# A recommendation model: VectorE's subtractions of two SBUF operands in the prologue, done in pieces of 256 columns

**Profile.** How to read it: one execution, slowest core, us unless ns; L and a number is a source line. 1 busy time by engine, 2 the same in 40 slices (tenths; PEclk the granted TensorE clock), 3 DMA queues, 4 the chain that set the end, 5 groups by cost and what they waited for, 6 DMA issues and landing times.

```text
span 569.4 us, 8684 instructions
## 1 busy us (share of the span) xinstructions
PE 523.2 (92%) x3192; PEld 443.2 (78%) x3192; DVE 265.7 (47%) x522; ACT 229.1 (40%) x504; POOL 402.6 (71%) x423
## 2 busy tenths in 40 slices
PE   1997789999999999999898999999898989989896
PEld 0785678888888889888787878788787869778785
DVE  3985764445353535344342535244343534344442
ACT  4464573524352535352432425343342425334241
POOL 6777777777777777777777777777777777777200
PEclk9998899999999999999998999999999999999999
DMA  7754743333333333333333333333333334333100
GB/s 175 221 154 87 187 94 52 54 54 51 56 50 52 54 51 53 52 52 53 52 55 51 51 53 53 54 53 51 53 53 52 52 53 52 53 52 55 24 1 1
DMA packets 16926, 36.67 MB, mean 64 GB/s; under 512 B 7792, under 2 KB 8048, under 8 KB 16912
## 3 DMA queue, kind: packets, MB, share of 16 engines
q0 software_dynamic: 13312, 27.29, 29.8%
q1 hardware_dynamic: 3504, 9.20, 5.5%
q10 hardware_dynamic: 96, 0.00, 0.0%
HBM read 36.46 MB, written 0.01 MB: 64 GB/s over the span
## 4 chain that ended last, share of the span: by engine, by line
PE 52%; POOL 27%; issue 10%; DMA 4%; DVE 3%; ACT 2%; SPq 1%; ACTq 0%; DVEq 0%
POOL ring L354 27%; PE banks L770 17%; PE banks L711 13%; PE banks L635 7%; PE banks L746 4%; PE turned L645 4%; PE banks L720 3%; DMA ring<-tables,rows 3%; PE banks L751 2%; PE banks L729 1%; DMA staged<-bot_w 1%; DVE h L563 1%; SPq L316 0%; DVE w_top L521 0%; ACT vecs L413 0%
## 5 line engine op out<-in xcount | busy, mean ns | idle before, releaser
L354 POOL DMA_INDIRECT ring<-tables,rows x416 | 401.5, 965 | 128.3 <-issue 123.4
L770 PE MATMUL banks<-w_top,z 128*128 128x512 f32 x768 | 196.7, 402 | 3.1 <-DVE w_top L521 1.6
L770 PEld LDWEIGHTS banks<-w_top,z 128*128 128x128 f32 x768 | 139.3, 189 | 33.4 <-ACT z L450 3.7
L711 PEld LDWEIGHTS banks<-vecs 128*123 128x123 f32 x1024 | 115.5, 191 | 5.1 <-issue 4.1
L711 PE MATMUL banks<-vecs 128*123 128x104 f32 x1024 | 117.3, 273 | 1.8 <-ACT vecs L413 1.3
L384 ACT ACTIVATE vecs<-turned 128x512 f32<-128x512 f32 (+1 forms) x56 | 56.5, 1010 | 114.1 <-PE turned L645 113.9
L588 DVE COPY dots<-banks 32x208 f32<-32x208 f32 (+1 forms) x128 | 67.6, 528 | 74.1 <-PE banks L711 72.9
L431 ACT ACTIVATE dots<-banks 32x208 f32<-32x208 f32 x128 | 67.9, 531 | 75.1 <-PE banks L711 74.3
L527 DVE COPY vecs<-turned 128x512 f32<-128x512 f32 (+1 forms) x56 | 56.0, 1001 | 53.6 <-PE turned L645 53.3
L645 PE MATMUL turned<-ident,ring 128*128 128x128 f32 x416 | 64.2, 276 | 16.7 <-DMA ring<-tables,rows 16.6
L645 PEld LDWEIGHTS turned<-ident,ring 128*128 128x128 f32 x416 | 49.4, 142 | 28.3 <-issue 12.4
(11 more groups left out here) (60 smaller groups left out, 357.3 us busy)
## 6 DMA issues: line engine op xcount, KB each, us to landing
ring<-tables,rows POOLq DMA_INDIRECT x416, 3.3
staged<-top_w SPq DMA_DIRECT2D x12, 512.0 KB, 4.2
staged<-dense SPq DMA_DIRECT2D x6, 128.0 KB, 4.8
staged<-bot_w SPq DMA_DIRECT2D x1, 512.0 KB, 6.6
b_rows<-top_b SPq DMA_DIRECT2D x1, 512.0 KB, 6.0
w_rows<-top_w SPq DMA_DIRECT2D x1, 512.0 KB, 6.9
staged<-bot_w SPq DMA_DIRECT2D x3, 64.0 KB, 2.2
rows<-indices SPq DMA_DIRECT2D x1, 182.0 KB, 2.6
```

The source lines that it names most:

```text
L354: nc.gpsimd.indirect_dma_start(out=ring[:, f, :], out_offset=None, in_=table_rows, in_offset=bass.IndirectOffsetOnAxis(ap=rows[:, k, f:f + ...
L711: last = nc.tensor.matmul(dot_banks[n][0:DOT_ROWS, g // 4, g % 4 * P:g % 4 * P + 4 * TABLES], group.rearrange("p q f -> p (q f)")[:, 0:DOT ...
L770: last = nc.tensor.matmul(C[:, c, :], z0[:, zs, k, :], w_top1[:, ws, k, outputs(c)], start=at == 0, stop=at == len(products) - 1)
```

**Old kernel.**

| what | value |
|---|---|
| median of 3 runs | 570.94 us (570.34 to 572.05) |
| the profiled execution's own time, and its span | 571.18 us, 569.4 us |
| TensorE matmul busy | 523.2 us (92%) |
| GpSimd busy | 402.6 us (71%) |
| VectorE busy | 265.7 us (47%) |
| chain that ended last, by engine | PE 52%; POOL 27%; issue 10%; DMA 4%; DVE 3% |
| gathers (L354) | 416, mean 965 ns, median 945 ns, longest 1982 ns |
| gathers in the first 90 us | 63, mean 1076 ns |
| subtractions of L521 for `w_top`, 128 x 1024 | 12, mean 1227 ns |
| subtractions of L573, 128 x 1024 | 4, mean 1225 ns |

**Computes.**

```python
x = relu(dense_x @ bot_w0.T + bot_b0)          # 13 -> 512
x = relu(x @ bot_w1.T + bot_b1)                # 512 -> 256
x = relu(x @ bot_w2.T + bot_b2)                # 256 -> 128
ly = vmap(lambda W, idx: W[idx])(emb_W, lS_i)  # 26 tables, rows of 128
T = concatenate([x[:, None, :], transpose(ly, (1, 0, 2))], axis=1)
Z = einsum('bid,bjd->bij', T, T)
R = concatenate([x, Z[:, _LI, _LJ]], axis=1)   # 128 + 351 = 479
z = relu(R @ top_w0.T + top_b0)                # 479 -> 1024
z = relu(z @ top_w1.T + top_b1)                # 1024 -> 1024
p = sigmoid(z @ top_w2.T + top_b2)
```

**Modification.** Both subtractions whose operands all lie in SBUF are issued as several instructions of 256 columns in place of one. That touches 19 subtractions of 1024 columns and one of 512; the one of 256 columns stays as it is. The semaphore is raised by the last piece.

```diff
+PIECE = 256
...
-                nc.vector.tensor_tensor(low, slot, high.bitcast(F32), ALU.subtract).then_inc(low_made, 1)
+
+                for at in range(0, RAW[n][3], PIECE):
+                    some = slice(at, at + PIECE)
+                    last = nc.vector.tensor_tensor(low[:, some], slot[:, some], high[:, some].bitcast(F32), ALU.subtract)
+                last.then_inc(low_made, 1)
...
-                        nc.vector.tensor_tensor(h1[:, 1, :, :], relu[:, :, :], h1[:, 0, :, :].bitcast(F32),
-                                                ALU.subtract).then_inc(h1_low, 1)
+                        for m in range(M2):
+                            for at in range(0, ROUND, PIECE):
+                                some = slice(at, at + PIECE)
+                                last = nc.vector.tensor_tensor(h1[:, 1, m, some], relu[:, m, some],
+                                                               h1[:, 0, m, some].bitcast(F32), ALU.subtract)
+                        last.then_inc(h1_low, 1)
```

**After the run.** The kernel now needs 0.75% less time.

The changed kernel takes 567.38 us (median of 6, 565.19 to 568.38) against 571.17 us before (6 runs, 570.34 to 572.48): ratio 0.9925, 95% interval 0.9901 to 0.9949. Faster by 3.8 us by the medians; the profiled execution is 5.4 us shorter (span 564.0 against 569.4).

The account below looks back on a forecast made before the run. The prediction took GpSimd's 416 back-to-back gathers, followed by a fixed tail, to bound the kernel. Blocked gathers' 7.7 us less 2 us left gave a 5.7 us gain and a time of 565.4 us, range 563.8 to 572.8.

Parts of the forecast that it names:

- GpSimd sets the pace: Whole span: 416 gathers back to back, one every 1.25 us; a microsecond saved anywhere should come off the end.
- catch up from 212 us on: Later kernel: TensorE catches up from 212 us on, then waits 16.6 us in all for gathered rows.
- 5.7 us would be saved: Gathers in the first 84 us: about 7.7 us of delay behind two-SBUF-operand subtractions falls to 2 us.
- late by 0.28 us at most: Gathers meeting pieces of 256: let in between pieces, each 0.28 us late at most, some 0.1 on average, about 20 meetings.
- The rival: Cut subtractions: GpSimd kept out through all pieces, some 15 gathers each 0.17 us later, about 573.5 us; slower by over 0.3%: 0.15.
- four pieces cost VectorE 1.40 us: Prologue: 1.40 us against 1.22 for five or six subtractions on TensorE's chain, about 1 us, absorbed by 16.6 us of waiting.
- GpSimd never waits for ring space: Gathers from 3.8 to 530.8 us: issued back to back, with no wait for ring space.
- a fixed tail: Kernel end, after the last gather: a tail taken as fixed, so saved gather time shortens the whole.
- The time: Whole kernel: 565.4 us, range 563.8 to 572.8; faster by over 0.3% 0.72, within 0.3% 0.13.

**Why the prediction was right, and where it was off.**

The main cause: in the kernel before, a GpSimd gather that started while VectorE was inside a subtraction of two SBUF operands was held until that subtraction had ended, by up to 1.04 us. In the first 84 us the gathers lost 8.3 us over their unblocked 945 ns (their excess), 7.7 us of it to such subtractions. GpSimd's 416 gathers run back to back and the last one sets the end, so these delays reached the end of the kernel. Cut into pieces of 256 columns, a subtraction lets a waiting gather in at the next boundary. The excess fell from 8.3 to 1.7 us, the last gather started at 525.0 us and not 530.8, and the span went from 569.4 to 564.0 us. A VectorE operation of 1.22 us with one operand in PSUM held no gather (0.94 us). With pieces of 512 columns the excess was 3.7 us, the longest gather 1.46 us, and the kernel took 567.95 us against 571.42 before; with whole subtractions and a small memset behind each, the excess was 9.2 us, the longest gather 1.99 us, and the time 572.57 us, no gain. So it is the cut, and not that VectorE's work falls at other moments. The memsets move that work only about half as far as the pieces do (0.8 us against 1.5 at 66 us), but single gathers say the same: each that is held is late by what is left of the piece that it met, and not of the whole subtraction.

The Trainium skill, SBUF — State Buffer, section "Who interferes with whom", says that a VectorE instruction with two SBUF inputs contends with a GpSimd instruction that reads SBUF. By that rule a gather that reads its row numbers from SBUF would wait for such a subtraction, and the traces agree: gathers wait for the subtractions of two SBUF operands (1.96 us in place of 0.945). Section "SBUF: two separate sides" of the same page says that whichever of the two starts first gets the ports "for the whole instruction". The traces agree for VectorE's side: with one piece of 512 columns ended and the next following without a gap, the gather got in, so the hold ends with the instruction. They differ for GpSimd's side: a gather of 0.95 us that had started 0.04 us before a subtraction did not hold it up (1.23 us).

Point by point:

- **That GpSimd sets the pace, and a microsecond saved in gathers comes off the end.** Held in the first pair of traces: gathers 6.6 us shorter in sum, last gather 5.8 us earlier, span 5.4 us shorter. By the medians 3.8 us came off in the first measurement and 5.5 us in the second. One reading was off without harm: TensorE was said to catch up from 212 us on, where only the chain passes to GpSimd; its first wait for rows comes after 270 us.
- **That 5.7 us would be saved, from 7.7 us of delay to 2.** Right in kind, a little low: of 8.3 us of excess 2.6 were to be left, and 1.7 were, so 6.6 us were saved. By the arithmetic used, a gather that meets pieces of 256 is late by 0.28 us at most; the longest was 0.22 us late.
- **The rival, that VectorE's overlapping records keep GpSimd out to the last piece.** Wrong: with two pieces of 512 a gather that started 0.05 us into the first took 1.46 us, what the end of the first piece gives, where the end of the second would have given 2.06 us.
- **That four pieces cost VectorE 1.40 us in place of 1.22, about 1 us on TensorE's chain in the prologue, which TensorE's later waiting absorbs.** Nearly right: four pieces took 1.43 us, and the last transposes of the first tile start at 50.0 to 50.8 us in three traces with pieces of 256, in place of 49.3. TensorE still waited 9.3 to 11.4 us for rows later.
- **That GpSimd never waits for ring space, so nothing else stands against the gain.** This step failed, by a small amount. Before, the gather into the ring's second unit for the third tile started at 82.0 us, 8.7 us after TensorE had freed that unit (73.3 us). The change brings that gather forward by 6.7 us and, in the first trace of the changed kernel, TensorE was 1.8 us later there: the room was used up, and GpSimd waited 0.65 us in all. In a second trace of the same kernel TensorE freed the unit at 73.6 us, 2.2 us before the gather, and nothing waited. The 16.6 us that TensorE waits for rows later in the kernel before were no protection here, as the ring ties the two engines together tile by tile.
- **That the last gather is followed by a fixed tail.** Not quite: over six traces, of five kernels, it took 38.6 to 40.1 us. In the second trace of the changed kernel, where it was 40.0 us, TensorE's granted clock was 0.87 in the 10 us around the last gather in place of 1.00, and the matmuls there took 1.6 us more than in the first. In all three traces with 40.0 or 40.1 us the clock falls there, and in none of the three with 38.6 to 39.0 us; what lowers it stays open.
- **The time.** 565.4 us was forecast and 567.38 measured; a second measurement of the same kernel gave 565.94. The term that was off is the share of the saved gather time that reaches the end: 3.8 us of 6.6 in the first set of runs, 5.5 in the second. Of the difference the traces show 0.65 us of ring waiting in one execution and up to 1.5 us of tail in another. Executions without a profile may hold either, and which of them made the first set's median higher stays open; with more room in the ring the kernel took 565.58 us, too close to 565.94 to say. The range of 563.8 to 572.8 us would also have held a kernel that had not changed, so it is not the range that bears the mechanism out, but the 6.6 us of gather time and the delays of single gathers.

**What to carry to other kernels.**

Where GpSimd issues gathers back to back and sets the pace, look for gathers longer than their median and at what VectorE runs when they start: each long VectorE instruction with two SBUF operands can hold one up to its end (here by up to 1.04 us). Cutting such an instruction cost VectorE about 0.07 us for each further piece here, and bounded the delay by the length of a piece; do it where VectorE has room. Then ask what the faster engine runs into next: here it was the ring that TensorE frees, with 8.7 us of room before, and after the change 2.2 us in one trace and none in another.

**What the runs showed of the hardware that was not expected.**

A gather needs to be let in only near its start. In the kernel before, the gather at 42.68 us, which started 0.04 us before a subtraction of 1.23 us, took 0.95 us, and neither was delayed. Where the two start within a few hundredths of a microsecond, either can be first. In the kernel with whole subtractions and a memset behind each, the gather at 67.19 us, 0.06 us into its subtraction, was held (1.99 us); this one, 0.05 us into its own, was not, and the subtraction took 1.30 us in place of 1.23:

```profile
52.55 0.94 POOL L355 DMA_INDIRECT ring<-tables,rows  x1 [0.30 <-issue]
```
```profile
52.50 1.30 DVE L575 TENSOR_TENSOR h<-relu,h 128x1024 fp32r<-128x1024 f32 x1 [0.53 <-DVE h L571]
```

Three gathers of the kernel before that began inside a subtraction agree with one sum, the subtraction's end less the gather's start less 0.13 us: 1.02 us by the sum and 1.01 measured at 28.07, 0.06 and 0.05 at 37.63, 0.96 and 0.97 at 66.48. The last two, with their subtractions:

```profile
37.63 1.00 POOL L354 DMA_INDIRECT ring<-tables,rows  x1 [0.30 <-issue]
...
66.48 1.91 POOL L354 DMA_INDIRECT ring<-tables,rows  x1 [0.30 <-issue]
```
```profile
36.59 1.23 DVE L521 TENSOR_TENSOR w_top<-staged,w_top 128x1024 fp32r<-128x1024 f32 x1 [0.20 <-ACT w_top L378]
...
66.35 1.22 DVE L521 TENSOR_TENSOR w_top<-staged,w_top 128x1024 fp32r<-128x1024 f32 x1
```

The additions of whole numbers that make the row addresses hold gathers too, as they have two SBUF operands and weren't cut. In the second trace of the changed kernel the longest gather is of that kind (start us, us, what):

```profile
21.55 1.26 POOL L355 DMA_INDIRECT ring<-tables,rows  x1 [0.31 <-issue]
```
```profile
21.45 0.54 DVE L492 CUSTOM_DVE_ANT_0 rows<-rows,wrapped 128x728 uint16<-128x728 uint16 x1
```

The addition ends at 21.99 us, and 21.99 - 21.55 - 0.13 = 0.31 us is the delay of that gather (1.26 us in place of 0.945).
